# Graph network kernel, first node stage: an addition moved from TensorE to VectorE, a quarter of the normalisation from ScalarE to GpSimd

## The chip, the cores and the metric

The kernel runs on one core of a Trainium2 chip. The metric is the device time of one execution in microseconds; three runs of the kernel before were timed. In the views of the profile PE is TensorE, PEld its weight loads, DVE is VectorE, ACT ScalarE, POOL GpSimd, SP SyncE.

## The reference, cut to what matters

Two graph layers follow each other, each with a residual and a layer norm over 100000 nodes of 160 values (64 scalars and 32 vectors of 3). Messages of 25000 edges are summed per node; the node part of the first layer is:

```python
skip_s = s @ W_skip0                                  # 64 -> 96
skip_v = jnp.einsum('nmi,mk->nki', v, W_skip1)        # 32 x 3 -> 32 x 3
out_s = agg_s @ W_out_s + skip_s
out_v = jnp.einsum('nmi,mk->nki', agg_v, W_out_v) + skip_v
fs = jax.nn.silu(out_s[:, :64])
gate = jax.nn.sigmoid(out_s[:, 64:96])
x = layernorm(x + concat([fs, gate[:, :, None] * out_v]))
```

## The kernel before

There are four stages one after the other: edges of layer 0 (to some 975 us), nodes of layer 0 (some 975 to 1672 us), edges of layer 1, nodes of layer 1 (from some 2330 us). The edge stages apply the out weights to the messages already and add them into a table `sums0` (192 values a node: 96 scalars, then 96 for the vectors). The first node stage, the only one that the change touches, goes over `GROUPS` = 196 groups of 512 nodes: 128 partitions, `J` = 4 tiles of one node per partition. All is fp32.

Each engine runs its own list of turns (`run_turns`), one group further in each turn: turns -4 to 15 are written out, then a hardware loop of 16 turns a pass goes over turns 16 to 191 (11 passes), then the last turns are written out. Inside a turn the engine works for several groups at different distances; s is the turn's own group:

- SyncE (`sync_nodes`): loads `node_x` and `node_sums` of group s+8, stores the normalised rows of group s-3 once `norm_ready` says so. There are 16 buffers of `node_x`, 8 of `node_sums` and 8 of `node_y`.
- TensorE (`pe_nodes`): 8 transposes of `node_x` of group s+2 (L710, L711), then for group s+1 the skip products into `o_psum` (two buffers). The 4 tiles lie in pairs in the PSUM banks; for each pair (h = 0, 1) there is first one product of `ident` with the summed vectors (L723, 192 columns; fp32, so each product shows as two instructions), which starts the bank's accumulation, and then the products with `w_skip_s` (L725) and `w_skip_v` (L726) add to it. It waits for `xt_ready` and for `gated_ready` of group s-1, which frees the buffer.
- ScalarE (`act_nodes`): tanh for the gate (L816) and silu (L819) of group s, the copy of the transposes of s+2 (L826), and the normalisation of s-3, four instructions `scale * y + bias` of 160 columns (L841), written to `node_x`.
- VectorE (`dve_nodes0`): the gating of s (L990, reads the vectors in PSUM), four statistics of s-1 (L967), the addition of the summed scalars to the products of s+1 (L1004, `node_t`), four moments of s-1 (L977), four shifts of s-2 (L1015), variance + eps of s-1 (L1024).
- GpSimd (`pool_nodes0`): variance ** -0.5 of s-2 (L481), y + x of s (L496).

`wait_apart` is a wait with a no-operation of its own.

Of the kernel before, what the change touches and what calls it, by code (L numbers as in the profile page):

```python
# [18 lines left out]
P = 128  # L19
# [8 lines left out]
J = 4  # L28
# [79 lines left out]
def build_gnn(nc, t_in, out):  # L108
# [12 lines left out]
    with ctx:  # L121
# [178 lines left out]
        def node_layer(k):  # L300
            L = Layer(k)
            L.sums_w = OUT0 if k == 0 else OUT1
            L.x_dram = t_in["x_rows"] if k == 0 else x1_rows
            L.sums = sums0 if k == 0 else sums1
            L.out_w = ROW if k == 0 else D
            L.out_dram = x1_rows if k == 0 else out
            n = lambda x: "%s_n%d" % (x, k)

            L.x = [node_x[:, b, :, :] for b in range(RING)]
            L.agg_slots = RING // 2 if k == 0 else RING  # L310
            L.agg_flat = [node_sums[:, b * J * L.sums_w:(b + 1) * J * L.sums_w] for b in range(L.agg_slots)]
            L.agg = [t.rearrange("p (j w) -> p j w", w=L.sums_w) for t in L.agg_flat]
            L.agg_ring = node_sums[:, 0:L.agg_slots * J * L.sums_w].rearrange("p (b j w) -> p b j w", j=J, w=L.sums_w)
            L.loaded, L.stored = node_loaded, node_stored
            L.xt_done, L.xt_ready, L.o_done = sem(n("xt_done")), sem(n("xt_ready")), sem(n("o_done"))
            L.y_ready, L.stats_ready, L.mv_ready = sem(n("y_ready")), sem(n("stats_ready")), sem(n("mv_ready"))
            L.varp_ready, L.rstd_ready = sem(n("varp_ready")), sem(n("rstd_ready"))
            L.shift_ready, L.norm_ready = sem(n("shift_ready")), sem(n("norm_ready"))
            if k == 0:
                L.t_ready, L.silu_ready, L.tanh_ready = sem(n("t_ready")), sem(n("silu_ready")), sem(n("tanh_ready"))  # L320
                L.gated_ready = sem(n("gated_ready"))
            else:
                L.angle_step, L.angle_ready, L.sin_ready = sem(n("angle_step")), sem(n("angle_ready")), sem(n("sin_ready"))
                L.factor_step, L.factors_ready, L.z_ready = sem(n("factor_step")), sem(n("factors_ready")), sem(n("z_ready"))
                L.turned = sem(n("turned"))
            return L
# [52 lines left out]
        def sync_nodes(sp, L):  # L379
            lead = 8 if L.k == 0 else 14  # L380

            def turn(s):
                t = s.plus(lead)
                if t.exists:
                    b, a = t.slot(RING), t.slot(L.agg_slots)
                    if t.back(RING):
                        if L.k == 0:
                            sp.wait_ge(L.stored[b], 16 * served(L, t.plus(-RING)))
                        else:
                            sp.wait_ge(L.y_ready, t.n - RING + 1)  # L390
                    sp.dma_start(L.x[b].rearrange("p j w -> p (j w)"), group(L.x_dram, t, ROW)).then_inc(L.loaded[b], 16)
                    if L.k == 0 and t.back(L.agg_slots):
                        sp.wait_ge(L.t_ready, t.n - L.agg_slots + 1)
                        sp.wait_ge(L.o_done, t.n - L.agg_slots + 1)
                    sp.dma_start(L.agg_flat[a], group(L.sums, t, L.sums_w)).then_inc(L.loaded[b], 16)
                t = s.plus(-3)
                if t.exists:
                    b = t.slot(RING)
                    sp.wait_ge(L.norm_ready, t.n + 1)
                    res = L.x[b] if L.k == 0 else node_y[t.slot(Y_RING)][:, :, :]  # L400
                    sp.dma_start(group(L.out_dram, t, L.out_w), res.rearrange("p j w -> p (j w)")).then_inc(L.stored[b], 16)

            run_turns(sp, GROUPS, RING, lead, 3, turn)
# [71 lines left out]
        def pool_rstd(pool, L, t):  # L475

            b = t.slot(2)
            pool.wait_ge(L.varp_ready, t.n + 1)
            if t.back(2):
                pool.wait_ge(L.norm_ready, t.n - 1)  # L480
            nc.gpsimd.tensor_tensor(node_rstd[b][:, :], node_varp[b][:, :], minus_half[:, 0:J], ALU.pow).then_inc(L.rstd_ready, 1)  # L481

        def pool_nodes0(pool, L):
            gp = nc.gpsimd

            def turn(s):
                t = s.plus(-2)
                if t.exists:
                    pool_rstd(pool, L, t)
                t = s  # L490
                if t.exists:
                    b, b16 = t.slot(Y_RING), t.slot(RING)
                    wait_apart(pool, L.loaded[b16], 32 * served(L, t))
                    pool.wait_ge(L.silu_ready, t.n + 1)
                    pool.wait_ge(L.gated_ready, t.n + 1)
                    gp.tensor_tensor(node_y[b][:, :, :], node_y[b][:, :, :], L.x[b16][:, :, 0:D], ALU.add).then_inc(L.y_ready, 1)  # L496

            run_turns(pool, GROUPS, RING, 4, 3, turn)

# [194 lines left out]
        def pe_nodes(pe, L):  # L694
# [6 lines left out]
            def turn(s):  # L701
                t = s.plus(2)
                if t.exists:
                    b, b16 = t.slot(2), t.slot(RING)
                    xt, x = xt_psum[b], L.x[b16]
                    pe.wait_ge(L.loaded[b16], 32 * served(L, t))
                    if t.back(2):
                        wait_apart(pe, L.xt_ready, t.n - 1)
                    for j in range(J):
                        nc.tensor.transpose(xt[:, j * P:(j + 1) * P], x[:, j, 0:P], ident[:, :])  # L710
                        last = nc.tensor.transpose(xt[:, (J + j) * P:(J + j + 1) * P], x[:, j, D - P:D], ident[:, :])  # L711
                    last.then_inc(L.xt_done, 1)
                t = s.plus(1)
                if t.exists:
                    b, a = t.slot(2), t.slot(L.agg_slots)
                    o, xT = o_psum[b], node_xT[b]
                    pe.wait_ge(L.xt_ready, t.n + 1)
                    if t.back(2):
                        pe.wait_ge(L.gated_ready if L.k == 0 else L.y_ready, t.n - 1)
                    for h in range(2):  # L720
                        two = slice(2 * h, 2 * h + 2)
                        if L.k == 0:
                            mm(o[:, two, 96:192], ident[:, :], L.agg[a][:, two, 96:192], start=True, stop=False)  # L723
                        for j in (2 * h, 2 * h + 1):
                            mm(o[:, j, 0:so], xT[:, j * P:(j + 1) * P], ws[:, 0:so], start=L.k == 1, stop=L.k == 1)  # L725
                            last = mm(o[:, j, so:so + V3], xT[:, (J + j) * P:(J + j + 1) * P], wv[:, :], start=L.k == 1, stop=L.k == 1 or j % 2 == 1)  # L726
                    last.then_inc(L.o_done, 1)

            run_turns(pe, GROUPS, RING, 4, 3, turn)
# [68 lines left out]
        def act_nodes(act, L):  # L798
            f = nc.scalar.activation

            def turn(s):
# [9 lines left out]
                if t.exists and L.k == 0:  # L811
# [4 lines left out]
                    f(node_gate[b][:, :, :], node_t[b][:, :, S:96], ACT.Tanh, scale=0.5).then_inc(L.tanh_ready, 1)  # L816
                    if t.back(Y_RING):
                        act.wait_ge(L.norm_ready, t.n - Y_RING + 1)
                    f(y[:, :, 0:S], node_t[b][:, :, 0:S], ACT.Silu).then_inc(L.silu_ready, 1)  # L819
                t = s.plus(2)  # L820
                if t.exists:
# [14 lines left out]
                if t.exists:  # L836
                    b, y = t.slot(2), node_y[t.slot(Y_RING)]
                    act.wait_ge(L.shift_ready, t.n + 1)
                    res = L.x[t.slot(RING)][:, :, 0:D] if L.k == 0 else y
                    for j in range(J):  # L840
                        last = f(res[:, j, :], y[:, j, :], ACT.Identity,  # L841
                                 bias=node_shift[b][:, j:j + 1], scale=node_rstd[b][:, j:j + 1])
                    last.then_inc(L.norm_ready, 1)
# [136 lines left out]
        def dve_nodes0(dve, L):  # L980
            v = nc.vector

            def turn(s):
                t = s
                if t.exists:
                    b, y = t.slot(2), node_y[t.slot(Y_RING)]
                    dve.wait_ge(L.tanh_ready, t.n + 1)
                    if t.back(Y_RING):
                        dve.wait_ge(L.norm_ready, t.n - Y_RING + 1)
                    v.scalar_tensor_tensor(y[:, :, S:D].rearrange("p j (m c) -> p j m c", c=3),  # L990
                                           node_gate[b][:, :, :].unsqueeze(3).to_broadcast((P, J, V, 3)), 1.0,
                                           o_psum[b][:, :, 96:192].rearrange("p j (m c) -> p j m c", c=3),
# [5 lines left out]
                if t.exists:  # L998
# [2 lines left out]
                    dve.wait_ge(L.o_done, t.n + 1)  # L1001
                    if t.back(2):
                        dve.wait_ge(L.silu_ready, t.n - 1)
                    v.tensor_tensor(node_t[b][:, :, :], o_psum[b][:, :, 0:96], L.agg[a][:, :, 0:96], ALU.add).then_inc(L.t_ready, 1)  # L1004
                t = s.plus(-1)
                if t.exists:
# [2 lines left out]
                if t.exists:  # L1009
                    b = t.slot(2)  # L1010
                    dve.wait_ge(L.rstd_ready, t.n + 1)
                    if t.back(2):
                        dve.wait_ge(L.norm_ready, t.n - 1)
                    for j in range(J):
                        last = v.tensor_scalar(node_shift[b][:, j:j + 1], node_mv[b][:, j, 0:1], node_rstd[b][:, j:j + 1], -1.0,  # L1015
                                               ALU.mult, ALU.mult)
# [138 lines left out]
```

## Time and profile before

| what | us |
|---|---|
| median of 3 runs | 2985.8 |
| lowest, highest | 2984.57, 2990.55 |
| the profiled execution | 2979.3 |
| its span from first to last instruction | 2977.5 |
| busy in the span: TensorE | 2391.6 |
| busy: VectorE | 2054.8 |
| busy: ScalarE | 1777.8 |
| busy: GpSimd | 2097.9 |

Busy times are over all four stages, which have different limits; what the change is worth must be read in the first node stage alone. A group of instructions by line has a mean length, which includes latency: several in a row can start closer together than they last. An idle time is put down to what ended it; "issue" stands for time in which the engine waited for nothing that the profile shows.

### The profile page before, as it was taken

How to read it: one execution, taken by the hardware profiler on the slowest of the kernel's cores; microseconds unless marked ns; L12 is line 12 of the kernel's file. 1: busy time of each engine (PE TensorE's matmuls, PEld its weight loads, DVE VectorE, ACT ScalarE, POOL GpSimd, SP SyncE). 2: the span in 40 equal slices, each digit the busy share in tenths (PEclk: the TensorE clock that was granted, in tenths of full speed). 3: DMA queues.
4: the chain of work that ended last, by engine and by line, in shares of the span. 5: the costliest groups of instructions: out<-in, count | busy, mean ns of one | idle time of the engine just before them, and what ended most of it. 6: DMA issues, size and time to landing. Idle time of an engine off the chain costs nothing.

```text
span 2977.5 us, 70460 instructions
## 1 busy us (share of the span) xinstructions
PE 2391.6 (80%) x17068; PEld 2140.2 (72%) x17068; DVE 2054.8 (69%) x9619; ACT 1777.8 (60%) x4185; POOL 2097.9 (70%) x2128
## 2 busy tenths in 40 slices
PE   0038888888887899999999678788877699999997
PEld 0026676667666899999999566666666588888886
DVE  0025666666666588787777566666666499999998
ACT  0013333333333699899888544444444399999998
POOL 5026666666666577676676588787887489888888
PEclk9999999999999999999999799999999899999999
DMA  9976777777776899999988355555555799999995
GB/s 388 430 284 146 168 163 163 160 166 164 162 163 133 298 302 318 300 303 306 309 291 301 86 75 73 73 73 74 72 75 72 220 318 317 316 316 315 316 316 181
DMA packets 386844, 647.86 MB, mean 218 GB/s; under 512 B 124352, under 2 KB 213808, under 8 KB 382640
## 3 DMA queue, kind: packets, MB, share of 16 engines
q1 hardware_dynamic: 311472, 579.01, 58.8%
q0 software_dynamic: 75264, 67.79, 17.0%
q14 instruction: 87, 0.71, 0.1%
q8 instruction: 21, 0.34, 0.0%
HBM read 338.68 MB, written 307.92 MB: 217 GB/s over the span
## 4 chain that ended last, share of the span: by engine, by line
PE 25%; issue 21%; DMA 18%; DVE 11%; POOL 10%; ACT 6%; SPq 5%; another core or an unknown queue 2%; POOLq 1%; DVEq 0%; ACTq 0%
DMA sums<-acc,sidx 14%; PE wide L726 5%; PE wide L725 5%; PE wide L723 4%; SPq L342 4%; POOL sums L468 3%; PE wide L710 2%; PE wide L711 2%; DMA gidx<-in_dst_cols 2%; ACT node_y L841 2%; DVE wide L1039 2%; PE wide L639 2%; POOL got L453 2%; DVE node_stats L967 2%
## 5 line engine op out<-in xcount | busy, mean ns | idle before, releaser
L468 POOL DMA_INDIRECT sums<-acc,sidx x392 | 634.7, 1619 | 275.1 <-issue 100.1
L725 PE MATMUL wide<-w_skip_s,node_xT 128*128 128x96 f32 (+1 forms) x3136 | 585.3, 268 | 60.4 <-DVE node_y L1050 60.4
L726 PE MATMUL wide<-w_skip_v,node_xT 128*128 128x96 f32 x3136 | 630.2, 283 | 0.0
L725 PEld LDWEIGHTS wide<-w_skip_s,node_xT 128*128 128x128 f32 x3136 | 496.9, 192 | 100.2 <-issue 100.0
L481 POOL TENSOR_TENSOR node_rstd<-node_varp,minus_half 128x4 f32<-128x4 f32 x392 | 398.7, 1017 | 218.2 <-DVE node_varp L1024 167.1
L726 PEld LDWEIGHTS wide<-w_skip_v,node_xT 128*128 128x128 f32 x3136 | 478.9, 193 | 0.0
L639 PE MATMUL wide<-w_fc_in_s,hsT 128*128 128x288 f32 (+1 forms) x784 | 275.2, 434 | 250.2 <-DVE prod L947 122.9
L763 ACT ACTIVATE xs<-wide 128x448 f32<-128x448 f32 (+1 forms) x196 | 96.3, 491 | 594.9 <-PE wide L640 594.9
L826 ACT ACTIVATE node_xT<-wide 128x1024 f32<-128x1024 f32 x392 | 393.6, 1004 | 36.3 <-PE wide L711 36.3
L967 DVE BATCH_NORM_STATS2 node_stats<-node_y 128x6 f32<-128x160 f32 x1568 | 391.1, 312 | 0.1
L710 PE MATMUL wide<-ident,node_x 128*128 128x128 f32 x1568 | 365.2, 273 | 1.2 <-DMA node_sums<-sums 1.1
L711 PE MATMUL wide<-ident,node_x 128*128 128x128 f32 x1568 | 365.1, 273 | 0.0
L841 ACT ACTIVATE node_x<-node_y,node_shift,node_rstd 128x160 f32<-128x160 f32 x784 | 342.5, 511 | 13.0 <-DVE node_shift L1015 12.7
L841 ACT ACTIVATE node_y<-node_y,node_shift,node_rstd 128x160 f32<-128x160 f32 x784 | 342.1, 508 | 12.6 <-POOL node_shift L589 10.7
L453 POOL DMA_INDIRECT got<-in_x_rows,gidx x196 | 199.4, 1017 | 211.2 <-DMA gidx<-in_dst_cols 150.8
L639 PEld LDWEIGHTS wide<-w_fc_in_s,hsT 128*128 128x128 f32 x784 | 125.7, 196 | 292.7 <-DVE prod L934 116.9
L904 DVE TENSOR_TENSOR sidx<-move,key 128x2 int32<-128x2 f32 x196 | 31.5, 160 | 421.9 <-DMA sums<-acc,sidx 421.8
L496 POOL TENSOR_TENSOR node_y<-node_y,node_x 128x640 f32<-128x640 f32 x196 | 281.4, 1436 | 48.0 <-DVE node_y L990 31.9
L670 PE MATMUL wide<-hid,w_fc 64*64 64x256 f32 (+1 forms) x392 | 128.6, 408 | 208.3 <-DMA got<-in_x_rows,gidx 189.5
L1039 DVE SCALAR_TENSOR_TENSOR wide<-wide,by_cos,node_x 128x160 f32<-128x160 f32 x784 | 243.2, 380 | 43.5 <-POOL by_cos L560 41.2
L453 POOL DMA_INDIRECT got<-x_rows,gidx x196 | 197.0, 1005 | 78.5 <-issue 67.7
L583 POOL TENSOR_TENSOR node_sums<-node_sums,by_sin 128x640 f32<-128x640 f32 x196 | 246.1, 1256 | 5.2
(116 smaller groups left out, 5695.6 us busy)
## 6 DMA issues: line engine op xcount, KB each, us to landing
sums<-node_sums SPq DMA_DIRECT2D x32, 2376.0 KB, 54.6
node_sums<-sums SPq DMA_DIRECT2D x196, 384.0 KB, 5.3
sums<-node_sums SPq DMA_DIRECT2D x92, 693.0 KB, 4.0
node_x<-in_x_rows SPq DMA_DIRECT2D x196, 322.0 KB, 4.2
x_rows<-node_x SPq DMA_DIRECT2D x196, 322.0 KB, 4.0
node_x<-x_rows SPq DMA_DIRECT2D x196, 322.0 KB, 3.7
node_sums<-sums SPq DMA_DIRECT2D x196, 322.0 KB, 4.8
out_rows<-node_y SPq DMA_DIRECT2D x196, 320.0 KB, 3.5
```

Source lines behind the costliest of these rows:

```text
L453: nc.gpsimd.indirect_dma_start(L.got[b][:, a, S:S + ROW], None, L.rows, bass.IndirectOffsetOnAxis(ap=L.gidx[b][:, a:a + 1], axis=0)).then_ ...
L468: nc.gpsimd.indirect_dma_start(L.sums, bass.IndirectOffsetOnAxis(ap=L.sidx[b][:, a:a + 1], axis=0), L.acc[b][:, a, :], None, bounds_check= ...
L481: nc.gpsimd.tensor_tensor(node_rstd[b][:, :], node_varp[b][:, :], minus_half[:, 0:J], ALU.pow).then_inc(L.rstd_ready, 1)
L639: mm(pWX[:, a, 0:end], L.hsT[:, e], fc2_in_s[:, :], start=True, stop=True)
L710: nc.tensor.transpose(xt[:, j * P:(j + 1) * P], x[:, j, 0:P], ident[:, :])
L711: last = nc.tensor.transpose(xt[:, (J + j) * P:(J + j + 1) * P], x[:, j, D - P:D], ident[:, :])
L725: mm(o[:, j, 0:so], xT[:, j * P:(j + 1) * P], ws[:, 0:so], start=L.k == 1, stop=L.k == 1)
L726: last = mm(o[:, j, so:so + V3], xT[:, (J + j) * P:(J + j + 1) * P], wv[:, :], start=L.k == 1, stop=L.k == 1 or j % 2 == 1)
L826: f(node_xT[b][:, :], xt_psum[b][:, 0:XT], ACT.Copy).then_inc(L.xt_ready, 1)
L841: last = f(res[:, j, :], y[:, j, :], ACT.Identity, bias=node_shift[b][:, j:j + 1], scale=node_rstd[b][:, j:j + 1])
L967: last = nc.vector.bn_stats(node_stats[:, j, :], node_y[t.slot(Y_RING)][:, j, :])
L1039: last = v.scalar_tensor_tensor(o[:, j, :], o[:, j, :], by_cos[h.slot(2)][:, t.offset % BATCH, j:j + 1], L.x[b16][:, j, 0:D], ALU.mult, AL ...
```

## The change

For the second pair of tiles in a group (h = 1) the ident product is dropped, and its four skip products start on their own. Instead VectorE adds the summed vectors of these two tiles to `o_psum` in place (2 x 96 columns), ahead of the addition for `node_t`. Of the four normalisations of a group ScalarE does three; the last one (j = 3) is a GpSimd `tensor_scalar` with two per-partition scalars, the third item of GpSimd's turn. A new semaphore `last_normed` counts it; the store, GpSimd's L481, ScalarE's silu and two VectorE instructions (the gating and the shifts) wait for it too.

```diff
@@ -318,7 +318,7 @@
             L.shift_ready, L.norm_ready = sem(n("shift_ready")), sem(n("norm_ready"))
             if k == 0:
                 L.t_ready, L.silu_ready, L.tanh_ready = sem(n("t_ready")), sem(n("silu_ready")), sem(n("tanh_ready"))
-                L.gated_ready = sem(n("gated_ready"))
+                L.gated_ready, L.last_normed = sem(n("gated_ready")), sem(n("last_normed"))
             else:
                 L.angle_step, L.angle_ready, L.sin_ready = sem(n("angle_step")), sem(n("angle_ready")), sem(n("sin_ready"))
                 L.factor_step, L.factors_ready, L.z_ready = sem(n("factor_step")), sem(n("factors_ready")), sem(n("z_ready"))
@@ -397,6 +397,8 @@
                 if t.exists:
                     b = t.slot(RING)
                     sp.wait_ge(L.norm_ready, t.n + 1)
+                    if L.k == 0:
+                        sp.wait_ge(L.last_normed, t.n + 1)
                     res = L.x[b] if L.k == 0 else node_y[t.slot(Y_RING)][:, :, :]
                     sp.dma_start(group(L.out_dram, t, L.out_w), res.rearrange("p j w -> p (j w)")).then_inc(L.stored[b], 16)
 
@@ -477,6 +479,8 @@
             b = t.slot(2)
             pool.wait_ge(L.varp_ready, t.n + 1)
             if t.back(2):
+                if L.k == 0:
+                    wait_apart(pool, L.last_normed, t.n - 1)
                 pool.wait_ge(L.norm_ready, t.n - 1)
             nc.gpsimd.tensor_tensor(node_rstd[b][:, :], node_varp[b][:, :], minus_half[:, 0:J], ALU.pow).then_inc(L.rstd_ready, 1)
 
@@ -494,6 +498,12 @@
                     pool.wait_ge(L.silu_ready, t.n + 1)
                     pool.wait_ge(L.gated_ready, t.n + 1)
                     gp.tensor_tensor(node_y[b][:, :, :], node_y[b][:, :, :], L.x[b16][:, :, 0:D], ALU.add).then_inc(L.y_ready, 1)
+                t = s.plus(-3)
+                if t.exists:
+                    b, j = t.slot(2), J - 1
+                    wait_apart(pool, L.shift_ready, t.n + 1)
+                    gp.tensor_scalar(L.x[t.slot(RING)][:, j, 0:D], node_y[t.slot(Y_RING)][:, j, :], node_rstd[b][:, j:j + 1],
+                                     node_shift[b][:, j:j + 1], ALU.mult, ALU.add).then_inc(L.last_normed, 1)
 
             run_turns(pool, GROUPS, RING, 4, 3, turn)
 
@@ -719,11 +729,12 @@
                         pe.wait_ge(L.gated_ready if L.k == 0 else L.y_ready, t.n - 1)
                     for h in range(2):
                         two = slice(2 * h, 2 * h + 2)
-                        if L.k == 0:
+                        summed = L.k == 0 and h == 0
+                        if summed:
                             mm(o[:, two, 96:192], ident[:, :], L.agg[a][:, two, 96:192], start=True, stop=False)
                         for j in (2 * h, 2 * h + 1):
-                            mm(o[:, j, 0:so], xT[:, j * P:(j + 1) * P], ws[:, 0:so], start=L.k == 1, stop=L.k == 1)
-                            last = mm(o[:, j, so:so + V3], xT[:, (J + j) * P:(J + j + 1) * P], wv[:, :], start=L.k == 1, stop=L.k == 1 or j % 2 == 1)
+                            mm(o[:, j, 0:so], xT[:, j * P:(j + 1) * P], ws[:, 0:so], start=not summed, stop=not summed)
+                            last = mm(o[:, j, so:so + V3], xT[:, (J + j) * P:(J + j + 1) * P], wv[:, :], start=not summed, stop=not summed or j % 2 == 1)
                     last.then_inc(L.o_done, 1)
 
             run_turns(pe, GROUPS, RING, 4, 3, turn)
@@ -816,6 +827,7 @@
                     f(node_gate[b][:, :, :], node_t[b][:, :, S:96], ACT.Tanh, scale=0.5).then_inc(L.tanh_ready, 1)
                     if t.back(Y_RING):
                         act.wait_ge(L.norm_ready, t.n - Y_RING + 1)
+                        act.wait_ge(L.last_normed, t.n - Y_RING + 1)
                     f(y[:, :, 0:S], node_t[b][:, :, 0:S], ACT.Silu).then_inc(L.silu_ready, 1)
                 t = s.plus(2)
                 if t.exists:
@@ -837,7 +849,7 @@
                     b, y = t.slot(2), node_y[t.slot(Y_RING)]
                     act.wait_ge(L.shift_ready, t.n + 1)
                     res = L.x[t.slot(RING)][:, :, 0:D] if L.k == 0 else y
-                    for j in range(J):
+                    for j in range(J - 1 if L.k == 0 else J):
                         last = f(res[:, j, :], y[:, j, :], ACT.Identity,
                                  bias=node_shift[b][:, j:j + 1], scale=node_rstd[b][:, j:j + 1])
                     last.then_inc(L.norm_ready, 1)
@@ -987,6 +999,7 @@
                     dve.wait_ge(L.tanh_ready, t.n + 1)
                     if t.back(Y_RING):
                         dve.wait_ge(L.norm_ready, t.n - Y_RING + 1)
+                        dve.wait_ge(L.last_normed, t.n - Y_RING + 1)
                     v.scalar_tensor_tensor(y[:, :, S:D].rearrange("p j (m c) -> p j m c", c=3),
                                            node_gate[b][:, :, :].unsqueeze(3).to_broadcast((P, J, V, 3)), 1.0,
                                            o_psum[b][:, :, 96:192].rearrange("p j (m c) -> p j m c", c=3),
@@ -1001,6 +1014,8 @@
                     dve.wait_ge(L.o_done, t.n + 1)
                     if t.back(2):
                         dve.wait_ge(L.silu_ready, t.n - 1)
+                    two = o_psum[b][:, 2:4, 96:192]
+                    v.tensor_tensor(two, two, L.agg[a][:, 2:4, 96:192], ALU.add)
                     v.tensor_tensor(node_t[b][:, :, :], o_psum[b][:, :, 0:96], L.agg[a][:, :, 0:96], ALU.add).then_inc(L.t_ready, 1)
                 t = s.plus(-1)
                 if t.exists:
@@ -1011,6 +1026,7 @@
                     dve.wait_ge(L.rstd_ready, t.n + 1)
                     if t.back(2):
                         dve.wait_ge(L.norm_ready, t.n - 1)
+                        dve.wait_ge(L.last_normed, t.n - 1)
                     for j in range(J):
                         last = v.tensor_scalar(node_shift[b][:, j:j + 1], node_mv[b][:, j, 0:1], node_rstd[b][:, j:j + 1], -1.0,
                                                ALU.mult, ALU.mult)
```

## Rows read from the trace of the kernel before

**Rows 1.** The page: span of the profiled execution.
```profile
span 2977.5 us, 70460 instructions
```

**Rows 2.** Busy time by stretch; columns: PE, PEld, DVE, ACT, POOL, clock, DMA share, GB/s.
```profile
1270.00:1310.00 40.00, 40.00 (x344) 40.00 (x343) 34.82 (x188) 39.32 (x89) 30.86 (x27) 1.00 0.96 323
2400.00:2900.00 500.00, 459.16 (x3841) 425.83 (x3840) 492.93 (x2082) 477.04 (x1161) 449.28 (x761) 1.00 0.95 317
985.00:990.00 5.00, 5.00 (x45) 5.00 (x44) 1.57 (x3) 2.92 (x4) 0.97 (x1) 1.00 1.04 405
```

**Rows 3.** Waits in the whole first node stage: total us, times, longest us.
```profile
POOL node_rstd L481 <- DVE node_varp L1024: 167.1, 185, 4.0
DVE node_t L1004 <- PE wide L726: 67.9, 130, 1.8
...
DVE node_y L990 <- ACT node_x L841: 19.3, 6, 3.4
DVE node_mv L977 <- issue: 18.6, 10, 3.1
DVE node_y L990 <- issue: 16.6, 4, 4.8
```

**Rows 4.** Chain that ended last, one steady turn: start us, us, what.
```profile
1159.88 0.33 PE wide L723 x2
...
1161.07 0.35 PE wide L723 x2
1161.43 0.19 PE wide L725 x2
...
1161.85 0.22 PE wide L725 x2
...
1163.16 0.33 PE wide L723 x2
```

**Rows 5.** The same chain, longest pieces of the stage, nine passes apart.
```profile
1089.99 1.75 ACT node_x L841 x4
...
1590.79 1.75 ACT node_x L841 x4
```

**Rows 6.** VectorE in order of time where a pass begins; idle before in brackets.
```profile
1151.77 0.55 DVE L990 SCALAR_TENSOR_TENSOR node_y<-node_gate,wide 128x384 f32<-128x384 f32 x1 [3.22 <-ACT node_x L841]
...
1154.84 0.38 DVE L977 BATCH_NORM_AGGREGATE node_mv<-node_stats 128x2 f32<-128x6 f32 x4 [1.15 <-issue]
```

**Rows 7.** Instruction queue in 1147 to 1155, 1155 to 1160, 1160 to 1200 us: packets, MB, share.
```profile
q14 instruction: 2, 0.02, 0.6%
...
q14 instruction: 1, 0.01, 0.4%
...
q14 instruction: 2, 0.02, 0.1%
```

**Rows 8.** VectorE in order of time just after such a stop.
```profile
1156.13 1.00 DVE L967 BATCH_NORM_STATS2 node_stats<-node_y 128x6 f32<-128x160 f32 x4
1157.05 0.54 DVE L1004 TENSOR_TENSOR node_t<-wide,node_sums 128x384 f32<-128x384 f32 x1
1157.51 0.36 DVE L977 BATCH_NORM_AGGREGATE node_mv<-node_stats 128x2 f32<-128x6 f32 x4
...
1158.79 0.99 DVE L967 BATCH_NORM_STATS2 node_stats<-node_y 128x6 f32<-128x160 f32 x4
```

**Rows 9.** GpSimd groups by line, 1100 to 1600 us: busy us, mean ns, idle before.
```profile
L496 POOL TENSOR_TENSOR node_y<-node_y,node_x 128x640 f32<-128x640 f32 x144 | 206.8, 1436 | 28.2 <-DVE node_y L990 28.2
...
L481 POOL TENSOR_TENSOR node_rstd<-node_varp,minus_half 128x4 f32<-128x4 f32 x144 | 146.7, 1019 | 123.9 <-DVE node_varp L1024 122.6
```

**Rows 10.** The same view of the second node stage, 2400 to 2900 us.
```profile
L1039 DVE SCALAR_TENSOR_TENSOR wide<-wide,by_cos,node_x 128x160 f32<-128x160 f32 x640 | 198.4, 379 | 7.1 <-POOL by_cos L560 7.1
...
L557 POOL TENSOR_SCALAR angle_cosine<-angle_square 128x32 f32<-128x32 f32 x20 | 4.4, 220 | 1.4
```

**Rows 11.** VectorE in order of time in the second node stage.
```profile
2603.30 1.24 DVE L1039 SCALAR_TENSOR_TENSOR wide<-wide,by_cos,node_x 128x160 f32<-128x160 f32 x4
```

## The prediction

> **What bounds the kernel now.** I read the page for the span, then cut out the first node stage (980 to 1672 us, all that the change touches) and read its steady turns, its waits, TensorE's and VectorE's own sequence, and the chain of waits from one pass of the loop to the next. The profiled span is 2977.5 us [rows 1], and the execution took 2979.3 us. In a 40 us stretch without disturbance TensorE is busy for all 40.00 us, ScalarE 39.32, VectorE 34.82, GpSimd 30.86, at granted clock 1.00 (2.4 GHz), with the DMA share at 0.96 [rows 2]. The reader should see that here TensorE has no gap, and ScalarE hardly one. The waits agree: VectorE sits waiting for TensorE's last product 130 times for 67.9 us, 0.52 us each, and GpSimd waits 167.1 us for VectorE's variance [rows 3]. So both receivers of new work have room. TensorE's sequence repeats after 3.28 us (first ident product of a group at 1159.88, of the next at 1163.16) [rows 4]. That is the turn: one group of 512 nodes.
>
> But a turn of the whole stage is longer. The same four normalisations stand in the chain at 1089.99 and, nine passes of the loop later, at 1590.79 [rows 5]: 500.80 / 9 = 55.64 us for a pass of 16 turns, where 16 x 3.28 = 52.5. The missing 3.2 us are two stops of VectorE at each turning back, ten times: one before its first instruction of the pass (L990) and one before L977, six computing instructions later [rows 6]. Over the stage they are 19.3 + 16.6 = 35.9 us and 18.6 us [rows 3], 3.6 and 1.9 us for each of ten turnings. With them goes an instruction transfer each: two packets of the instruction queue in the 8 us around them, one directly behind, then two in 40 us [rows 7]. So VectorE's program comes in pieces, each good for some five or six turns, and the loop's head lies just ahead of a piece's end: the first piece arrives, lasts six computing instructions, and the next one is not there yet. TensorE loses only 3.2 of the 5.5 us, because VectorE, with its slack, delivers the gated vectors some 2 us before they are needed.
>
> **The change, part by part.** *TensorE.* Removed is the ident product of the second half of each group: 0.35 us of its chain, while the w_skip_s product behind it rises from 0.19 to the 0.22 us of one that follows a normal product [rows 4]. 3.28 - 0.35 + 0.03 = 2.96 us a turn. The flags of the other products change, not their number.
>
> *VectorE.* Its own pace shows just after a stop, when everything is ready: four L967 at 1156.13, the next four at 1158.79, so 2.66 us a turn [rows 8]. Added: one addition over 2 x 96 columns, PSUM and SBUF in, PSUM out, queued between the statistics and node_t, so that node_t, the moments, the shift, the variance and the next gating all come later by its length. L1004 with 384 columns keeps its successor back by 0.46 us (1157.05 to 1157.51), four L967 with 160 columns each by 0.92 / 4 = 0.23 us (1156.13 to 1157.05) [rows 8]. That is 0.23 us for 224 columns more, so 192 columns would take 0.46 - 192 x 0.00103 = 0.26. L1039, which writes 160 columns to PSUM, takes more than L967, (1.24 - 0.38) / 3 = 0.29 [rows 10, 11]. Bounds: 0.23 below, and above the 0.54 that all of L1004 lasts [rows 8]. I take 0.30, as nearest in kind to L1039: 2.96 us. Two more waits a turn on last_normed, ahead of L1015 and L990, ask for GpSimd's work of turns ago and are free while GpSimd keeps up.
>
> *ScalarE* loses one of four normalisations, 1.75 / 4 = 0.44 us [rows 5]: from 39.32 / 40 x 3.28 = 3.22 to 2.79 us. That is needed: it could not have followed TensorE to 2.96.
>
> *GpSimd* has 1.02 (L481) + 1.44 (L496) = 2.46 us a turn [rows 9]. Added: one tensor_scalar on 160 columns with two per-partition scalars. The trace has none. Its nearest kind takes 0.22 us for 32 columns (L557); the 640-column addition gives (1.436 - 0.220) / 608 = 2.0 ns a column, which would make 0.22 + 128 x 0.0020 = 0.48 us [rows 9, 10]. Below, 0.22; above, 1.02, since L481 takes that for four columns and shows that an operation can be far slower here than its size. I take 0.40, and 0.1 for the two added waits: 2.96 us. It is last in GpSimd's turn; behind it wait the next variance power, and the store of group s-3. GpSimd's reciprocal roots are needed by VectorE's L1015 more than a microsecond after they can be ready, and the loads run eight groups ahead, so a store later by up to 1 us costs nothing until the end.
>
> The Trainium skill ("GPSIMD Engine Reference", 4.1 Engine selection) speaks against this edit: ordinary elementwise work belongs on VectorE, GpSimd being about 2x slower for two-input operations, one-input ones near line rate. L496's 1436 ns for 640 columns is 2.2 ns each, which agrees; by the one-input rate of that section the new operation would be nearer 0.3 than 0.5 us, and the turn would be the same.
>
> *DMA.* Unchanged in bytes. Loads alone moved 405 GB/s in the stage's first stretch, the steady turns 323 [rows 2]; turns of 2.96 us ask for 323 x 3.28 / 2.96 = 358. The share of 0.96 is thus no ceiling.
>
> *The stops.* VectorE gets 17 additions and some waits in the turns written out ahead of the loop, and more in the loop. The loop's head moves by more than one turn's work against the pieces, so the short first piece should become one of several turns, and the second piece arrive under work. The first stop stays, as the loop gets longer, not shorter. The second node stage turns back without any: VectorE is busy 492.93 of 500 us [rows 2], its turn having 13 computing instructions against 15 here. The Trainium skill ("Runtime: NRT & Kernel Launch", Instruction fetch mechanics) has the same picture, a taken branch out of the kept window forcing a fetch; its 16 KiB blocks are not what the trace shows, where the five packets make 0.05 MB, some 10 KB each [rows 7]. By its rule alone the first stop stays as well.
>
> **The sum.** TensorE 2.96, VectorE 2.96, GpSimd 2.96: three engines at one pace, that pass work to each other, so I take 2.98 a turn. VectorE's slack is gone, so the remaining stop counts in full: a pass is 16 x 2.98 + 3.6 = 51.3 us against 55.64. Ten passes: 43 us. The other 36 turns: 36 x (3.28 - 2.98) = 11 us. Gain 54 us: 2979.3 - 54 = 2925 for an execution like the profiled one. The median of the runs shown is 6.5 us higher, 2985.8, and the prediction goes by it: 2932 us.
>
> **The rivals.** (A) The forecast, own range 2918 to 2946 (addition at 0.26 to 0.35 us, stop 2.9 to 4.5): 0.52.
> (B) Both stops stay: each pass 16 x 2.98 + 5.5 = 53.2, gain 24 + 11 = 35, 2951. For it: all ten turnings have both now. Against it: the place of the second depends on where a piece ends. 0.16.
> (C) No stop at all, as in the second node stage: 16 x 2.98 = 47.7, gain 79 + 11 = 90, 2896. Against it: the loop grows. 0.10.
> (D) GpSimd becomes the bound at some 0.85 us for the new operation: 3.35 us a turn with waits. It absorbs the stops, 16 x 3.35 = 53.6, gain 20 - 2 = 18, 2968. For it: L481's 1.02. 0.10.
> (E) Slower. One mechanism: GpSimd's operation with two scalar operands is handled slowly. Its turn must pass 55.64 / 16 = 3.48, so the operation 0.9 to 1.0 us; at 1.3 us the turn is 3.85, a pass 61.6, +60 and 36 x 0.57 = +20: 3066. 0.06.
> (F) No change: the DMA share of 0.96 is a ceiling for mixed traffic after all, near 3.2 us a turn, and stores that come later cost the rest. Against it the 405 GB/s. 2985. 0.06.
>
> **How the numbers follow.** The range 2900 to 2965 holds A and B and leaves out C, most of D, E and F, about 2 in 10 with their overlap. Faster by over 0.2% (6 us, about what a measurement of this kernel can tell from no change) is A to D, 0.88; the same 0.05; slower 0.07, which is E and a little of F.
>
> **What would show it.** After: the ident products come every 2.9 to 3.0 us; VectorE no longer waits for TensorE's product by half a microsecond; the new addition lasts near 0.4 us with 0.3 to its successor; the new GpSimd operation lasts 0.3 to 0.5 us; L990's stop of about 3.6 us remains at ten turnings and L977's is gone; a pass is near 51 us. The prediction is wrong if GpSimd's operation is near a microsecond, if the pass stays above 54 us, or if the stops go or grow.

## The result and the profile after

| | before | after |
|---|---|---|
| median of 7 runs, us | 2984.6 | 2962.0 |
| lowest to highest | 2978.0 to 2990.6 | 2955.5 to 2970.8 |
| ratio, 95% interval | | 0.9922 [0.9907, 0.9938] |
| span of the profiled execution | 2977.5 | 2961.1 |

The kernel became faster by 0.8%, 23 us where 54 us were forecast. The time lies within the range, near its upper end, and that by luck: a gain larger than forecast in one stage paid for part of a loss in another that the sum didn't have. Of the runs below, one execution of after_pad (3854.6 us, clock 0.58) and one of gps_8cols (3355.9 us, clock 0.82) were slow ones and are left out of the medians. First, busy time by stretch of the kernel after (columns as in [rows 2]), once in the first and once in the second node stage:

```profile
1100.00:1500.00 400.00, 400.00 (x3447) 395.30 (x3446) 399.86 (x2120) 365.65 (x796) 381.58 (x399) 1.00 0.99 349
2450.00:2850.00 400.00, 352.54 (x2772) 334.04 (x2773) 358.03 (x1505) 343.40 (x836) 322.28 (x543) 0.92 0.85 282
```

In the first stage TensorE and VectorE never stand still. In the second, which the change doesn't touch, VectorE is busy 358 of 400 us where it had 493 of 500 [rows 2], and TensorE's clock has come down to 0.92. The waits of the kernel after say why; first those of VectorE in its first node stage (990 to 1598 us), then those in its second (2300 us to the end):

```profile
DVE wide L1018 <- PE wide L737: 21.8, 2, 20.6
DVE node_shift L1031 <- POOL node_rstd L485: 1.3, 2, 1.1
DVE wide L1018 <- issue: 1.3, 3, 0.7
DVE node_y L1003 <- ACT node_gate L827: 0.8, 2, 0.4
```

```profile
DVE wide L1055 <- issue: 38.0, 10, 5.1
DVE wide L1055 <- PE wide L737: 7.6, 12, 1.4
DVE node_mv L989 <- issue: 7.4, 10, 1.7
```

The 20.6 us are a single wait at the start of the stage. Both kinds of stop that stood ten times each in the first node stage [rows 3] are gone there, and ten and ten of them stand in the second: once before the first instruction of the pass, once a little later, as in [rows 6]. The instruction queue moved with them: in 1100 to 1500 us of the kernel after it carries no packet at all, in 2450 to 2850 us these (packets, MB, share):

```profile
q14 instruction: 36, 0.29, 0.2%
```

Before, it was the other way round. The kernel before in 1100 to 1500 us, then in 2450 to 2850:

```profile
q14 instruction: 36, 0.29, 0.3%
q14 instruction: 1, 0.01, 0.0%
```

A row for the length of each loop is a register instruction of the store queue, executed once a turn for 160 turns; from its first to its last start are 159 turns with nine turnings back of VectorE between them. For the kernel before (first, then second node stage), and for the one after:

```profile
L401 SPq MOVE x_rows<-node_x x160: 29/29/29, 1042.7 to 1590.8; - x160
L401 SPq MOVE out_rows<-node_y x160: 29/29/29, 2410.2 to 2906.8; - x160
```

```profile
L403 SPq MOVE x_rows<-node_x x160: 29/29/29, 1049.5 to 1529.6; - x160
L403 SPq MOVE out_rows<-node_y x160: 29/29/29, 2340.1 to 2886.4; - x160
```

The last start less the first is the length. First stage: 548.1 to 480.1 us, -68.0. Second stage: 496.6 to 546.3 us, +49.7. That is the story: the change won more than forecast in its own stage, and lost most of it in another.

### The profile page after: what moved, and what is told of

Its sections match the earlier page's. It is cut to its first block and busy times, and to the rows that moved or that the text cites. A ratio compares the mean times of both kernels' runs of the same rounds, so it can differ in the third digit from the quotient of the medians.

```text
span 2961.1 us, 70509 instructions
## 1 busy us (share of the span) xinstructions
PE 2365.0 (80%) x16676; PEld 2115.7 (71%) x16676; DVE 2112.6 (71%) x9815; ACT 1697.9 (57%) x3989; POOL 2186.0 (74%) x2324
## 5 line engine op out<-in xcount | busy, mean ns | idle before, releaser
L736 PE MATMUL wide<-w_skip_s,node_xT 128*128 128x96 f32 (+1 forms) x3136 | 600.3, 274 | 88.4 <-DVE node_y L1066 88.3
L737 PE MATMUL wide<-w_skip_v,node_xT 128*128 128x96 f32 x3136 | 643.4, 288 | 0.0
L737 PEld LDWEIGHTS wide<-w_skip_v,node_xT 128*128 128x128 f32 x3136 | 490.9, 197 | 0.0
L649 PE MATMUL wide<-w_fc_in_s,hsT 128*128 128x288 f32 (+1 forms) x784 | 282.3, 444 | 255.5 <-DVE prod L946 128.6
L720 PE MATMUL wide<-ident,node_x 128*128 128x128 f32 x1568 | 373.6, 278 | 1.0 <-DMA node_sums<-sums 1.0
L721 PE MATMUL wide<-ident,node_x 128*128 128x128 f32 x1568 | 373.4, 277 | 0.0
L853 ACT ACTIVATE node_x<-node_y,node_shift,node_rstd 128x160 f32<-128x160 f32 x588 | 261.0, 509 | 3.4 <-DVE node_shift L1031 3.1
```

The source lines that it names most:

```text
L649: mm(pWX[:, a, 0:end], L.hsT[:, e], fc2_in_s[:, :], start=True, stop=True)
L853: last = f(res[:, j, :], y[:, j, :], ACT.Identity, bias=node_shift[b][:, j:j + 1], scale=node_rstd[b][:, j:j + 1])
```

## The experiments

All times are medians, and a ratio is to the kernel before of the same set; every set ran beside the kernel before on the same chip, which gave 2981 to 2983 us. "Memsets" are one-column memsets of an unused tile in VectorE's queue, at a place where VectorE has time; they only shift what follows in its program.

**before_pad and after_pad: the same kernels, with VectorE's program shifted.**

```diff
+            for n in range(22):      # before_pad; after_pad has none here
+                v.memset(filler[:, n:n + 1], 0.0)
             dve_nodes0(dve, nodes[0])
+            for n in range(60):      # before_pad; after_pad: 45
+                v.memset(filler[:, n:n + 1], 0.0)
             dve_edges(dve, layers[1])
```

> The kernel before, with 22 one-column memsets in VectorE's queue ahead of the first node stage and 60 ahead of the second edge stage; nothing else. Theory 1 (whether VectorE stops at a turning back depends only on where the loop lies in its instruction stream): the stops at the ten turnings of the first node stage vanish, a pass goes from 55.6 to 52.5 us, the second node stage keeps its 50.0 us a pass, and the whole is some 31 us faster than before, near 2953. Theory 2 (the stops come from traffic or from the work of the stage): the memsets change nothing, 2984 or a few us more.

> The changed kernel, with 45 one-column memsets in VectorE's queue ahead of the second edge stage. Theory 1: the first node stage stays as in the changed kernel (48.3 us a pass, no stops), the stops in the second node stage vanish (55.1 to 50.0 us a pass, eleven passes), and the whole is some 51 us faster than the changed kernel, near 2911. Theory 2 (the second node stage is slower because of what the first leaves, or by GpSimd's state): it stays near 2962.

Measured: before_pad 2947.3 us (0.9888 [0.9859, 0.9918] of before), after_pad 2902.0 us (0.9743 [0.9705, 0.9780]). The loops, first and second node stage, of before_pad and of after_pad:

```profile
L402 SPq MOVE x_rows<-node_x x160: 29/29/29, 1043.7 to 1563.7; - x160
L402 SPq MOVE out_rows<-node_y x160: 29/29/29, 2378.6 to 2875.2; - x160
```

```profile
L404 SPq MOVE x_rows<-node_x x160: 29/29/29, 1043.4 to 1523.6; - x160
L404 SPq MOVE out_rows<-node_y x160: 29/29/29, 2329.3 to 2825.4; - x160
```

520.0 and 496.6 us; 480.2 and 496.1 us. So 82 idle memsets (22 and 60) are worth 34 us to the old kernel and 45 are worth 60 us to the new one. In neither window, 1100 to 1500 or 2450 to 2850 us, do these two kernels move more than one packet of instructions. Theory 1 stands, theory 2 falls. The worth of the change itself, with no stop in either kernel, is 2947.3 - 2902.0 = 45 us. after_pad does all the work of the kernel after and is 2.6% faster than before: the shift is the better half of the story.

**before_stop1: no operation changed, the stops moved.** As before_pad, but 22 and 20 memsets.

> The kernel before with 22 memsets ahead of the first node stage and only 20 ahead of the second edge stage: no operation of a group is changed, but by theory 1 the stops move from the first node stage to the second, as in the changed kernel: first stage 52.5 us a pass, second 55.1, so -31 and +51 us: near 3004. Theory 2: no difference, 2984.

Measured 3023.8 us, 1.0158 [1.0123, 1.0193]: slower than before, and by more than forecast. First stage as in before_pad; second:

```profile
L402 SPq MOVE out_rows<-node_y x160: 29/29/29, 2379.0 to 2935.7; - x160
```

556.7 us, 60 more than without stops, where the kernel after lost 49.7. This is the same kind of loss, made without any operation of the change.

**after_stop0 and after_one_stop: the stops brought back under the change.** The changed kernel with 100 and 64 memsets, and with 20 and 25.

> The changed kernel with 100 memsets ahead of the first node stage and 64 ahead of the second edge stage. By theory 1 this brings the stops back into the first node stage and takes them out of the second. The prediction's step, that a stop counts in full once VectorE has no slack, gives 48.3 + 5.5 = 53.8 us a pass there if both stops come and 51.9 with one; the second stage 50.0. So 2911 + 36 to 55 us: 2947 to 2966. If TensorE still hides 2 us of each stop as before the change: 51.5 us a pass. Theory 2: as the changed kernel, 2962, with the stops in the second stage.

> The changed kernel with 20 memsets ahead of the first node stage and 25 ahead of the second edge stage. By theory 1 the first node stage's loop again covers one piece too many, but its first piece now holds some four turns: the first stop at each turning is there (about 3.5 to 4 us), the second is gone, and the second node stage has none. That is the case that the prediction took as likeliest, with 51.3 us a pass. Expected: 48.3 + 4 = 52 us a pass, 2903 + 37 = 2940. If the time between stops and not the place of the pieces decides, it looks like after_pad, 2903, or like the changed kernel, 2962.

Measured 2963.6 us (0.9944 [0.9927, 0.9961]) and 2963.6 us (0.9941 [0.9918, 0.9963]). The first-stage loop of each:

```profile
L404 SPq MOVE x_rows<-node_x x160: 29/29/29, 1043.5 to 1580.4; - x160
```

```profile
L404 SPq MOVE x_rows<-node_x x160: 29/29/34, 1042.8 to 1581.4; - x160
```

536.9 and 538.6 us against 480.2: 6.3 and 6.5 us lost at each of nine turnings, with the second stage at 496.6 in both. after_one_stop is the case that the prediction took as likeliest: only the first stop exists. Its 2963.6 us missed my 2940, and happen to equal what the rival named for stops that stay where the changed kernel has them; the rows decide against that rival, as the stops are in the first stage here (538.6 us, 36 instruction packets in 1100 to 1500 us) and none is in the second. Waits in its first node stage, VectorE's and then TensorE's:

```profile
DVE node_y L1004 <- issue: 47.2, 10, 5.7
DVE wide L1019 <- PE wide L738: 9.7, 17, 0.7
PE wide L735 <- DVE node_y L1004: 46.6, 10, 5.5
```

One stop of 4.7 us costs more than 4.7 us. What comes on top is in the stretches around one of them (1140 to 1160 us, TensorE first, clock third from the end):

```profile
1140.00:1145.00 5.00, 4.40 (x38) 4.06 (x37) 3.64 (x20) 4.60 (x11) 4.44 (x6) 1.00 1.02 350
1145.00:1150.00 5.00, 1.51 (x6) 1.54 (x7) 2.21 (x9) 0.50 (x2) 1.51 (x2) 0.72 0.78 268
1150.00:1155.00 5.00, 5.00 (x29) 5.00 (x29) 4.31 (x27) 3.99 (x9) 3.57 (x5) 0.60 0.69 206
1155.00:1160.00 5.00, 5.00 (x47) 5.00 (x47) 4.41 (x22) 4.31 (x10) 4.28 (x5) 1.00 0.88 283
```

TensorE, with no slack left between it and VectorE, stood still for 4.1 us in one piece (0.6 us in the first row, 3.5 in the second; 46.6 / 10 = 4.7 us at an average stop), and came back at the lower of its two levels for a time: mean 0.60 of 2.4 GHz, 29 products in 5 us where the next stretch has 47, though it was busy for all 5 us. 18 products at 47 in 5 us are 1.9 us, which with 4.7 makes 6.6. These rows are one stop of ten. At a stop of the kernel before, TensorE was idle for 1.2 us (1150 to 1155), and 2.8 us in one piece at the next turning, and kept the clock at 1.00:

```profile
1145.00:1150.00 5.00, 5.00 (x45) 5.00 (x44) 3.02 (x18) 4.81 (x11) 3.44 (x3) 1.00 0.97 349
1150.00:1155.00 5.00, 3.82 (x33) 3.61 (x33) 2.08 (x8) 2.28 (x6) 1.43 (x1) 1.00 0.93 288
1205.00:1210.00 5.00, 2.19 (x19) 1.98 (x18) 1.93 (x6) 0.65 (x3) 1.34 (x1) 1.00 0.84 276
```

So the price of a turning is 3.1 us in the first stage before ((548.1 - 520.0) / 9), 5.5 us in the second stage after, and 6.3 to 6.7 us in these experiments. The Trainium skill ("TensorE: Matmul & The Clock Gate", Part 1: The HAM clock gate) says that a gate sets the clock of the array by how busy it has been recently. The rows agree: 4.1 us of idle time were followed by the lower level, 1.2 and 2.8 us were not.

**The parts alone, without stops.** add_only_pad has the addition but all four normalisations on ScalarE; gps_only_pad has GpSimd's part but both ident products and no addition.

```diff
 add_only_pad against after_pad
-                    for j in range(J - 1 if L.k == 0 else J):
+                    for j in range(J):
 gps_only_pad against after_pad
-                        summed = L.k == 0 and h == 0
+                        summed = L.k == 0
-                    v.tensor_tensor(two, two, L.agg[a][:, 2:4, 96:192], ALU.add)
```

> The addition on VectorE in place of the ident product, and all four normalisations back on ScalarE, with 45 memsets ahead of the second edge stage so that neither node stage stops. Theory 1: the turn is then ScalarE's, 3.1 to 3.2 us (its 3.22 us of busy time overlap by a little), not TensorE's 2.96: pass 50 to 51 us, whole near 2925, between before_pad (2947) and after_pad (2903). Rival (ScalarE never limits, GpSimd's part is not needed): as after_pad, 2903, with GpSimd freer even faster.

> The last normalisation on GpSimd, both ident products back on TensorE, no addition, memsets (20 and 60) so that neither node stage stops. Theory 1: the turn stays TensorE's 3.28 us, whole as before_pad, 2947 within 5 us. Rival (GpSimd's operation and the two scalars slow VectorE or the hand-over): slower than before_pad by more than 10 us. L1024 (the variance plus eps, 0.16 us before, 0.26 after) is watched: if GpSimd's work at the same moment is what makes it longer, it is above 0.16 here where the two overlap.

Measured: 2906.6 us (0.9735 [0.9700, 0.9771]) and 2949.1 us (0.9888 [0.9855, 0.9921]). Their first-stage loops:

```profile
L402 SPq MOVE x_rows<-node_x x160: 29/29/29, 1044.3 to 1529.0; - x160
```

```profile
L404 SPq MOVE x_rows<-node_x x160: 29/29/34, 1044.0 to 1565.8; - x160
```

484.7 and 521.8 us, so 3.05 and 3.28 us a turn. The addition alone brings nearly everything; ScalarE, whose busy time of 3.22 us a turn made that look like its bound, can do four normalisations in 3.05. GpSimd's part alone brings nothing, and on top of the addition 0.03 us a turn, some 5 us between the two medians, while the two ratios differ the other way: these intervals don't separate it from nothing. I had put ScalarE's bound at 3.1 to 3.2 and was wrong by what overlaps. ScalarE is busy for 400.00 of 400 us here (1100 to 1500), so 3.05 may well be its own bound. ScalarE in order of time, add_only_pad (start, us, then the group):

```profile
1299.48 1.62 ACT L843 ACTIVATE node_x<-node_y,node_shift,node_rstd 128x160 f32<-128x160 f32 x3
1300.72 0.58 ACT L818 ACTIVATE node_gate<-node_t 128x128 f32<-128x128 f32 x1
1300.92 0.69 ACT L821 ACTIVATE node_y<-node_t 128x256 f32<-128x256 f32 x1
```

Each starts before the one ahead has ended (1299.48 + 1.62 = 1301.10, the next at 1300.72), so durations in a row may sum to more than the turn.

**What sets the turn of 3.02 us.** Four kernels without stops. no_add_pad leaves VectorE's addition out (so the summed vectors of two tiles are missing), act_varp_pad moves the variance plus eps from VectorE to ScalarE (the diff has ScalarE's side), gps_8cols lets GpSimd normalise only 8 of 160 columns, pe_floor is no_add_pad and gps_8cols together.

```diff
 act_varp_pad, in ScalarE's turn
+                    f(node_varp[b][:, :], node_mv[b][:, :, 1], ACT.Identity, bias=eps[:, :]).then_inc(L.varp_ready, 1)
 gps_8cols
-                    gp.tensor_scalar(L.x[t.slot(RING)][:, j, 0:D], node_y[t.slot(Y_RING)][:, j, :], node_rstd[b][:, j:j + 1],
+                    gp.tensor_scalar(L.x[t.slot(RING)][:, j, 0:8], node_y[t.slot(Y_RING)][:, j, 0:8], node_rstd[b][:, j:j + 1],
```

> The changed kernel without VectorE's addition (the summed vectors of two of four tiles are left out), with 22 and 60 memsets so that neither node stage stops. If VectorE's chain sets the turn of 3.02 us, it falls to TensorE's pace: 2.95 to 2.96 us by the rows, 12 to 14 us less than after_pad: near 2890. If instead TensorE's own work is 3.0 us now or GpSimd's chain sets the turn, the time stays within 4 us of after_pad, 2903.

> The changed kernel with the variance plus eps moved from VectorE to ScalarE (after the silu), as the second node stage has it, memsets (14 and 65) so that neither node stage stops. VectorE gets 0.18 us a turn back and its turn would be 2.84 us; then TensorE sets 2.95 to 2.96 us, ScalarE has 2.67 + 0.2 to 0.3 us. Expected 2.96 us a turn and 2890, 12 us less than after_pad. Rival: the longer chain from moments over ScalarE to GpSimd's root becomes the limit, 3.0 us or more, 2900 to 2920.

> The changed kernel without stops (45 memsets, as after_pad), with GpSimd's normalisation cut to 8 of 160 columns: 152 columns of one tile in four stay as they were. If GpSimd sets the turn of 3.02 us (its three operations start 0.99, 1.42 and 0.61 us apart with no wait on others), the turn falls to that of TensorE or VectorE, 2.91 to 2.96 us, and the time to 2885 to 2893. If TensorE sets 3.02 us, nothing changes: 2903 within 4. If VectorE sets it, the fall is at most that of L1041, which should drop from 0.25 towards 0.16 us.

> The same cut of GpSimd's normalisation, and VectorE's addition left out too (22 and 60 memsets, no stops). What is left is TensorE's own pace: 2.95 to 2.96 us by the sum of the prediction, 2889. If gps_8cols is equal to it, TensorE is the next limit behind GpSimd; if gps_8cols is slower, VectorE's addition is.

| kernel | us | ratio to before | loop, us | turn, us |
|---|---|---|---|---|
| after_pad | 2902.0 | 0.9743 [0.9705, 0.9780] | 480.2 | 3.02 |
| no_add_pad | 2897.6 | 0.9712 [0.9678, 0.9746] | 480.7 | 3.02 |
| act_varp_pad | 2899.3 | 0.9727 [0.9691, 0.9762] | 481.0 | 3.03 |
| gps_8cols | 2892.8 | 0.9705 [0.9679, 0.9730] | 471.2 | 2.96 |
| pe_floor | 2888.2 | 0.9686 [0.9667, 0.9706] | 470.2 | 2.96 |

With less work on VectorE nothing moves; with less on GpSimd the turn falls to 2.96, and then VectorE's addition makes hardly any difference either (1.0 us of the loop). So GpSimd sets the turn of the kernel after, and TensorE stands right behind it at the 2.96 us that were forecast for it. GpSimd in order of time, kernel after:

```profile
1300.13 1.02 POOL L485 TENSOR_TENSOR node_rstd<-node_varp,minus_half 128x4 f32<-128x4 f32 x1
1301.12 1.43 POOL L500 TENSOR_TENSOR node_y<-node_y,node_x 128x640 f32<-128x640 f32 x1
1302.54 0.48 POOL L505 TENSOR_SCALAR node_x<-node_y,node_rstd,node_shift 128x160 f32<-128x160 f32 x1
1303.15 1.02 POOL L485 TENSOR_TENSOR node_rstd<-node_varp,minus_half 128x4 f32<-128x4 f32 x1
```

0.99 + 1.42 + 0.61 = 3.02 us, without an idle time that others end. The new operation lasts 0.48 us and takes 0.61 of the turn. My expectations for no_add_pad and act_varp_pad, near 2890, had VectorE in mind and missed, and the page supports that mistake: VectorE is busy for 399.86 of 400 us. The next section says what was in it.

## Why the prediction was wrong, point by point

- **TensorE, 2.96 us a turn**: right. pe_floor's 470.2 / 159 is 2.96.
- **VectorE's addition, 0.30 us to its successor**: 0.25 (the two additions of a turn start at 1300.86 and 1301.11 in the kernel after; the new one lasts 0.34 us). The lower estimate, 0.26 from the columns, was the better one; no extra time for writing PSUM shows.

```profile
1300.86 0.34 DVE L1018 TENSOR_TENSOR wide<-wide,node_sums 128x192 f32<-128x192 f32 x1
1301.11 0.54 DVE L1019 TENSOR_TENSOR node_t<-wide,node_sums 128x384 f32<-128x384 f32 x1
```

- **GpSimd, 0.40 for the operation and 0.1 for waits**: 0.48 + 0.13. The upper estimate by the 2.0 ns a column of the addition (0.48) met it, for another reason: 8 columns take 351 ns and 160 take 476, so by these two a column costs 0.8 ns and the rest, some 345 ns, is fixed. Section 4.1 of the Trainium skill's "GPSIMD Engine Reference" has GpSimd's one-input operations roughly at line rate; the 0.8 ns agree, next to the 1.03 ns a column that the prediction found on VectorE. The prediction's "nearer 0.3" left the fixed part out. The groups of gps_8cols and of the kernel after, 1100 to 1500 us:

```profile
L506 POOL TENSOR_SCALAR node_x<-node_y,node_rstd,node_shift 128x8 f32<-128x8 f32 x135 | 47.4, 351 | 0.0
L505 POOL TENSOR_SCALAR node_x<-node_y,node_rstd,node_shift 128x160 f32<-128x160 f32 x133 | 63.2, 476 | 0.0
```

- **The turn, 2.98 us**: 3.02, by GpSimd. 0.04 x 196 = 8 us of the miss.
- **ScalarE must be relieved to follow TensorE to 2.96**: its 3.22 was too high, but with all four normalisations the turn is 3.05 (add_only_pad) and with three and a short GpSimd operation 2.96 (gps_8cols). So relief was needed for 2.96; moved to GpSimd in full, it gave 3.02.
- **DMA is no ceiling**: right. The stage after runs at 349 GB/s, gps_8cols at 355, and in neither did an engine wait for a transfer between 1100 and 1500 us.
- **A remaining stop counts in full, 3.6 us, a pass of 51.3**: too low. after_one_stop, that very case, has (538.6 - 480.2) / 9 = 6.5 us a turning: the stop was longer (4.7 us), and behind the one shown above TensorE's clock fell.
- **The first stop stays, as the loop gets longer**: wrong. With the new code VectorE's loop in the first stage begins elsewhere and needs no reload at all. Rival C had this at 0.10 and 2896, and it would have been near: with the second stage undisturbed the time is 2902 (after_pad).
- **The second node stage turns back without any stop**: this is the step that failed. It was so before the change; I used that stage only as a witness, never asked what the same shift does to it, and put its change at nothing in the sum. The edit's instructions lie ahead of that loop too. 49.7 us were lost there, 5.5 at each turning; 45 memsets ahead of it (after_pad) bring them back.

In sum: 45 us from the turns (before_pad to after_pad), 34 us from the stops that went (before to before_pad), minus 60 us from those that came (after_pad to after), make 19 us from medians of different sets, and 23 were measured. The forecast 54 had 59 from the turns alone (0.30 x 196), 19 from a vanished second stop, and 24 less for a slack that was used up.

What decides whether a loop reloads is shown only from outside: in the first stage the old loop stops with no memsets ahead of it and not with 22, the new one not with none and stops with 20 and with 100; and a loop that stops comes with packets on the instruction queue, some five a pass. The Trainium skill ("Runtime: NRT & Kernel Launch", Instruction fetch mechanics) describes a small store of instructions refilled in blocks in order, so that a taken branch to a block no longer kept must wait. The runs agree. A packet is 8 KB by the finer rows (0.29 MB in 36), not the 10 KB that the prediction had from rounded ones, and whether a packet is a whole block no row shows, so its remark against blocks of 16 KiB isn't shown either. The runs also fit a reading that none of them tests by itself, as no trace shows where a block begins: what counts is the number of blocks that the loop touches, so its length and where it starts. What they do show is that length alone doesn't decide: the stage's longer loop stopped in neither after nor after_pad, where the shorter loop before did.

One more point of the addition stayed open: whether it could have cost the second stage less at another place of VectorE's list. It was not tried.

## What to carry to other kernels

An edit to one stage changes where the code of every later loop of that engine lies. If a page shows idle time "issue" at the turning of a loop, note it for each loop of each engine before and after, and try a few dozen idle instructions ahead of the loop before judging the edit itself: here that was worth 34 us of the old kernel and 60 of the new, against 45 for the edit. When three engines are brought to the same pace, find the slowest by taking work away from one at a time, as busy time no longer tells them apart.

## What the runs showed of the hardware

VectorE's variance plus eps (four columns; L1024 before, L1040 after, L1039 in the groups below) lasts longer when GpSimd works at the same moment. It took 0.16 us before and in gps_only_pad, where GpSimd waits for it and so stands still; 0.25 us after; and in no_add_pad, where VectorE comes to it earlier, 0.53 us. Groups of gps_only_pad and of no_add_pad, 1100 to 1500 us:

```profile
L1039 DVE TENSOR_SCALAR node_varp<-node_mv 128x4 f32<-128x4 f32 x121 | 19.3, 159 | 0.0
```

```profile
L1039 DVE TENSOR_SCALAR node_varp<-node_mv 128x4 f32<-128x4 f32 x132 | 69.2, 525 | 0.0
```

In order of time it ends just after GpSimd's addition does, however early it began. First no_add_pad, then VectorE in the kernel after, where that addition, shown above, runs from 1301.12 to 1302.55:

```profile
1300.13 1.44 POOL L501 TENSOR_TENSOR node_y<-node_y,node_x 128x640 f32<-128x640 f32 x1
1301.07 0.52 DVE L1039 TENSOR_SCALAR node_varp<-node_mv 128x4 f32<-128x4 f32 x1
```

```profile
1302.32 0.26 DVE L1040 TENSOR_SCALAR node_varp<-node_mv 128x4 f32<-128x4 f32 x1
```

The ends are 1301.57 and 1301.59, 1302.55 and 1302.58. So a part of VectorE's "busy" is waiting for GpSimd's instruction to end, which helps an engine that limits nothing to come to 399.86 of 400 us; in act_varp_pad, where VectorE no longer has this instruction, it is busy for 388.03. The Trainium skill ("SBUF — State Buffer", Who interferes with whom) has the rule: some VectorE instructions, tensor_scalar among them, can take the port pair shared with GpSimd, and who comes second is blocked until the other's instruction is over. These rows agree.
